# Recurrence step with its outputs in two halves in two PSUM banks, each turned and scanned by one instruction

### Which function is being tuned?

```python
mod = (silu(c) @ wmod).reshape(16, 6, 1, 1024)
sa, ca, ga, sb, cb, gb = mod[:, 0], ..., mod[:, 5]     # ga, gb: magnitude at least 0.25
h = layernorm(x) * (1 + ca) + sa                       # x: 16 x 2048 x 1024, float32
x = x + ga * attn(h)
h = layernorm(x) * (1 + cb) + sb
x = x + gb * ffn(h)        # 1024 -> 4096 -> gelu -> 1024, 8-bit fake-quantized weights + LoRA

def attn(x):               # a recurrence over the 2048 positions
    z = sigmoid(x @ Wg.T + bg)
    h = 0
    for t in range(2048):
        error = x[t] - (h @ Wr.T + br)
        h = d * h + (1 - d) * z[t] * error             # d = sigmoid(decay); y[t] = h
    return (layernorm(y) * ln_w + ln_b) @ Wo.T + bo
```

### What was edited?

The 256 output columns of each column group are split into features of blocks 0 to 3 and 4 to 7. TensorE makes the first half with 32 matmuls of 128 columns into one PSUM bank and signals it, then the second half with 32 more into a second bank. VectorE turns each half with its own instruction, which writes with a stride, and scans it with its own instruction (both batch rows in one scan); the scan writes straight into the history `y_h`, a ring of 384 positions, from which the next step's weights are loaded. The first 16 matmuls of the next step wait for the first half of the state, the others for the second as well. GpSimd's copy is gone. As the second bank is no longer free, the filler goes to other banks, with 4 matmuls in place of 6 and none at some positions. The factor `ga` is no longer multiplied into 16 blocks of Wo at setup, but into the attention output by GpSimd.

```diff
+KA = 4
+K0, KN = (0, KA), (KA, KC - KA)
...
-    def hist_gpsimd(gp, t):
-        h0 = (t // 128 % 3) * YH + (t % 128) * 16
-        gp.wait_ge(s_y, 2 * (t + 1))
...
-        gp.tensor_scalar(y_fm[:, h0:h0 + 16], y_s[:, 32 * (t % 4) + 1:32 * (t % 4) + 32:2],
-                         1.0, None, op0=ALU.mult).then_inc(s_hist, 1)
...
+    def turn_vector(ve, t, h):
+
+        tp = s_tp[:, 64 * K0[h]:64 * (K0[h] + KN[h])].rearrange("p (r k s) -> p k r s", r=32, s=2)
+        ve.wait_ge(s_mb if h else s_ma, t)
+        ve.transpose(tp[:, :, :, 1], ps_sc[:, 512 * h:512 * h + 32 * KN[h]]).then_inc(s_tb if h else s_ta, 1)
+
+    def scan_vector(ve, t, h):
+
+        m, n = 4 * K0[h], 4 * KN[h]
+        y0 = m * RL + t % RL
+        ve.tensor_tensor_scan(y_h[:, y0:y0 + (n - 1) * RL + 1:RL], s_tp[:, 64 * K0[h]:64 * K0[h] + n],
+                              s_cst[:, m:m + n], 0.0, ALU.mult, ALU.add).then_inc(s_yb if h else s_ya, 1)
+
     def step_vector(ve, t):
 
-
-        prev, cur, o = 32 * ((t - 1) % 4), 32 * (t % 4), 512 * (t % 2)
         uv = (t // 128 % 2) * UV + (t % 128) * 32
-        ve.tensor_tensor(s_dec[:], y_s[:, prev:prev + 32], dec2[:], op=ALU.mult)
+        y1 = RL + (t - 1) % RL
+        ve.tensor_tensor(s_dec[:, 1:32:2], y_h[:, y1:y1 + 30 * RL + 1:2 * RL], dec2[:], op=ALU.mult)
         ve.drain()
...
         ve.tensor_tensor(s_cst[:], s_dec[:], uv_st[:, uv:uv + 32], op=ALU.add)
-        if t >= 4:
-            ve.wait_ge(s_hist, t - 3)
-        ve.wait_ge(s_mm, t)
-        ve.transpose(s_tp[:, 16:272], ps_sc[:, o:o + 256])
-        ve.drain()
-        for g in range(2):
-            ve.tensor_tensor_scan(y_s[:, cur + 16 * g:cur + 16 * g + 16],
-                                  s_tp[:, g:g + 241:16], s_cst[:, 16 * g:16 * g + 16],
-                                  0.0, ALU.mult, ALU.add).then_inc(s_y, 1)
+        turn_vector(ve, t, 0)
+        turn_vector(ve, t, 1)
+        ve.wait_ge(s_ta, t)
+        scan_vector(ve, t, 0)
+        ve.wait_ge(s_tb, t)
+        scan_vector(ve, t, 1)
         ve.drain()
...
     def step_tensor(te, t):
-        prev, o = 32 * ((t - 1) % 4), 512 * (t % 2)
-        for k in range(KC):
-            if k == 0:
-                te.wait_ge(s_y, 2 * t)
-            yk = prev + 2 * k + 1
-            for j in range(4):
-                mm = te.matmul(ps_sc[32 * j:32 * j + 2, o:o + 256], y_s[:, yk:yk + 17:16],
-                               wrT[:, k * D + 256 * j:k * D + 256 * (j + 1)],
-                               start=(k == 0), stop=(k == KC - 1), skip_group_check=True)
-                if k == KC - 1 and j == 3:
-                    mm.then_inc(s_mm, 1)
+        for h in range(2):
+            for k in range(KC):
+                if h == 0 and k == 0:
+                    te.wait_ge(s_ya, t)
+                if h == 0 and k == KA:
+                    te.wait_ge(s_yb, t)
+                yk, kb = yrow(k, 0) + (t - 1) % RL, 2 * RL * KN[int(k >= KA)]
+                for j in range(4):
+                    c0 = k * D + 256 * j + 32 * K0[h]
+                    mm = te.matmul(ps_sc[32 * j:32 * j + 2, 512 * h:512 * h + 32 * KN[h]],
+                                   y_h[:, yk:yk + kb + 1:kb], wrT[:, c0:c0 + 32 * KN[h]],
+                                   start=(k == 0), stop=(k == KC - 1), skip_group_check=True)
+                    if k == KC - 1 and j == 3:
+                        mm.then_inc(s_mb if h else s_ma, 1)
...
-    def spare_tensor(te, t):
...
-        for i in range(6):
-            te.matmul(ps_sc[:, o:o + 256], wgT[:, i * 128:(i + 1) * 128], wrT[:, i * 256:(i + 1) * 256],
+    def spare_tensor(te, w, po):
...
+        for i in range(4):
+            te.matmul(o, wgT[:, i * 128:(i + 1) * 128], wrT[:, i * 256:(i + 1) * 256],
                       start=True, stop=True, skip_group_check=True)
```

More of the change, by code:

```diff
@@ L60, in build_program @@
     wgT = A("wgT", [128, KC * D], BF16)
-    woT = A("woT", [128, NB * KC * D], BF16)
+    woT = A("woT", [128, KC * D], BF16)
+    ga_rep = A("ga_rep", [128, NB * D], F32)
     gb_rep = A("gb_rep", [128, NB * D], F32)
@@ L71, in build_program @@
     modc = A("modc", [128, 64], F32)
-    dec2 = A("dec2", [128, 32], F32)
+    dec2 = A("dec2", [128, 16], F32)
     id_b = A("id_b", [128, 128], BF16)
@@ L105, in build_program @@
     lnbb = gb_rep
-    ga_rep, lst_b, rowt = wmodf[:, 0:D], wmodf[:, D:D + 640], wmodf[0:2, 2 * D:4 * D]
+    lst_b, rowt = wmodf[:, D:D + 640], wmodf[0:2, 2 * D:4 * D]
     s_one, s_iota, s_id = S("s_one"), S("s_iota"), S("s_id")
@@ L213, in setup_vector @@
         ve.tensor_scalar(vecs[:, OM:OM + 8], vecs[:, DF:DF + 8], -1.0, 1.0, op0=ALU.mult, op1=ALU.add)
-        for bb in range(2):
-            ve.tensor_copy(dec2[:, 16 * bb + 1:16 * bb + 16:2], vecs[:, DF:DF + 8])
+        for h in range(2):
+            for b in range(NB):
+                d0 = 2 * K0[h] + KN[h] * b
+                ve.tensor_copy(dec2[:, d0:d0 + KN[h]], vecs[:, DF + K0[h]:DF + K0[h] + KN[h]])
         for k in range(KC):
@@ L246, in setup_vector @@
         for k in range(KC):
-            ve.tensor_tensor(woF[:, k * D:(k + 1) * D], woF[:, k * D:(k + 1) * D], ps_p[:, 0:1024],
+            ve.tensor_tensor(woT[:, k * D:(k + 1) * D], woF[:, k * D:(k + 1) * D], ps_p[:, 0:1024],
                              op=ALU.subtract)
@@ L252, in setup_vector @@
             ve.wait_ge(s_gar, b + 1)
-            ve.tensor_copy(ga_rep, ps_p[:, 0:1024])
+            ve.tensor_copy(ga_rep[:, br], ps_p[:, 0:1024])
             ve.tensor_copy(gb_rep[:, br], ps_p[:, 1024:2048])
             ve.drain().then_inc(s_gav, 1)
-            ve.tensor_tensor(bo_rep[:, br], ga_rep, bo_keep[:], op=ALU.mult)
+            ve.tensor_tensor(bo_rep[:, br], ga_rep[:, br], bo_keep[:], op=ALU.mult)
             ve.tensor_tensor(bp_rep[:, br], gb_rep[:, br], bp_keep[:], op=ALU.mult)
-            for k in range(KC):
-                ve.tensor_tensor(woT[:, (b * KC + k) * D:(b * KC + k + 1) * D], woF[:, k * D:(k + 1) * D],
-                                 ga_rep, op=ALU.mult)
             ve.drain()
@@ L380, in build_program @@
         c.__exit__(None, None, None)
-    UV, YH = 4096, 2048
+    UV, RL = 4096, 384
     uv_st = A("uv_st", [128, 2 * UV], BF16)
-    y_fm = A("y_fm", [128, 3 * YH], BF16)
-    y_s = A("y_s", [128, 4 * 32], BF16)
-    s_tp = A("s_tp", [128, 514], F32)
+    y_h = A("y_h", [128, 32 * RL], BF16)
+    s_tp = A("s_tp", [128, 512], F32)
     s_dec = A("s_dec", [128, 32], F32)
@@ L411, in build_program @@
     mxc = h3[:, 4096:4352].bitcast(F32)
-    s_y, s_mm, s_hist = S("s_y"), S("s_mm"), S("s_hist")
+    s_ya, s_yb, s_ma, s_mb = S("s_ya"), S("s_yb"), S("s_ma"), S("s_mb")
+    s_ta, s_tb = S("s_ta"), S("s_tb")
     s_gx, s_gs, s_gv, s_gd, s_gm, s_gn, s_gt, s_ge = (
@@ L434, in yi, with yrow, uv_slots @@
     def yi(k, b):
-        return 8 * b + k
+        h = int(k >= KA)
+        return 2 * K0[h] + KN[h] * b + k - K0[h]
+    def yrow(k, b):
+        return (2 * yi(k, b) + 1) * RL
+    def uv_slots(c, e, s):
+        i, n = 2 * yi(e, 0) + s, 2 * KN[int(e >= KA)]
+        uv3 = uv_st[:, (c % 2) * UV:(c % 2 + 1) * UV].rearrange("p (t x) -> p x t", x=32)
+        return uv3[:, i:i + n + 1:n, :]
     def granules(po):
@@ L552, in main_sync @@
         sy.wait_ge(s_out, 16 * 2 * NCH)
-    def hist_gpsimd(gp, t):
-        h0 = (t // 128 % 3) * YH + (t % 128) * 16
-        gp.wait_ge(s_y, 2 * (t + 1))
-        if t >= 384 and t % 128 == 0:
-            gp.wait_ge(s_wo, 2 * (t // 128 - 2))
-        gp.tensor_scalar(y_fm[:, h0:h0 + 16], y_s[:, 32 * (t % 4) + 1:32 * (t % 4) + 32:2],
-                         1.0, None, op0=ALU.mult).then_inc(s_hist, 1)
     def uv_gpsimd(gp, c, e):
         n = 8 * c + e
-        uv3 = uv_st[:, (c % 2) * UV:(c % 2 + 1) * UV].rearrange("p (t x) -> p x t", x=32)
-        cu = 2 * e
         gp.wait_ge(s_ge, 2 * c + 2)
@@ L571, in uv_gpsimd @@
         gp.wait_ge(s_u, n + 1)
-        gp.tensor_tensor(uv3[:, cu + 1:cu + 18:16, :], hmp[:].rearrange("p (b t) -> p b t", b=NB),
-                         uv3[:, cu:cu + 17:16, :], op=ALU.mult)
+        gp.tensor_tensor(uv_slots(c, e, 1), hmp[:].rearrange("p (b t) -> p b t", b=NB),
+                         uv_slots(c, e, 0), op=ALU.mult)
         gp.drain().then_inc(s_uv, 1)
@@ L589, in att_gpsimd @@
         b, hh, o = i // 2, i % 2, (c % 2) * 2 + i // 2
-        xs = x1[:, o * D + hh * 512:o * D + (hh + 1) * 512]
+        xs, tp = x1[:, o * D + hh * 512:o * D + (hh + 1) * 512], tmpo[:, (i % 2) * 512:(i % 2 + 1) * 512]
         gp.wait_ge(s_att, 4 * c + i + 1)
+        gp.tensor_tensor(tp, tp, ga_rep[:, b * D + hh * 512:b * D + (hh + 1) * 512], op=ALU.mult)
         gp.wait_ge(s_xa, 2 * c + b + 1)
-        gp.tensor_tensor(xs, xs, tmpo[:, (i % 2) * 512:(i % 2 + 1) * 512], op=ALU.add).then_inc(s_wev, 1)
+        gp.drain()
+        gp.tensor_tensor(xs, xs, tp, op=ALU.add).then_inc(s_wev, 1)
     def out_gpsimd(gp, c, i):
@@ L616, in main_gpsimd @@
             for po in range(128):
```

(61 more changed lines are left out.)

### Where does the old version spend its time?

The page is one execution under the profiler, slowest core; times in us unless marked ns, Lnnn a source line. Parts: engine busy times, 40 slices in busy tenths (PEclk is TensorE's granted clock), DMA queues, the critical chain, the costliest instruction groups (busy, mean ns, idle before and its releaser), DMA issues.

```text
span 5187.7 us, 202341 instructions; the slowest of 8 cores (5157.7 to 5187.7 us)
## 1 busy us (share of the span) xinstructions
PE 4414.0 (85%) x81180; PEld 2802.5 (54%) x81180; DVE 2708.3 (52%) x10871; ACT 1379.8 (27%) x2136; POOL 1277.4 (25%) x2672
## 2 busy tenths in 40 slices
PE   6758877888989898888989898888989898988976
PEld 1335554655555565655556565655555565656543
DVE  1457755555555555555455555555555555555510
ACT  1020356222222222222221322222222222322033
POOL 1121223213141313223141313222131413132112
PEclk9889999999999999999999999999999999999988
DMA  7224366130403122131303122221304032221244
GB/s 207 90 82 128 107 203 173 55 104 29 126 23 104 55 76 83 50 93 39 116 23 112 47 83 76 60 83 48 111 21 124 33 94 65 67 81 56 90 139 150
DMA packets 227346, 454.64 MB, mean 88 GB/s; under 512 B 55664, under 2 KB 56304, under 8 KB 223280
## 3 DMA queue, kind: packets, MB, share of 16 engines
q1 hardware_dynamic: 221312, 416.14, 26.3%
q0 software_dynamic: 5104, 25.55, 1.8%
HBM read 407.56 MB, written 33.55 MB: 85 GB/s over the span
## 4 chain that ended last, share of the span: by engine, by line
PE 61%; DVE 15%; issue 7%; DMA 4%; DVEq 3%; ACT 3%; POOLq 1%; ACTq 0%; POOL 0%; SPq 0%
PE ps_sc L1008 38%; PE ps_f L1108 9%; DVE s_tp L740 8%; PE ps_p L1131 8%; DVE y_s L743 5%; DMA xg<-x 2%; PE ps_p L1073 2%; DVEq L746 2%; PE ps_f L1034 2%; PE ps_f L1110 1%; PE ps_f L1076 1%; DVE s_dec L732 1%; ACT sfc L922 1%; DMA h<-W_fc 1%; DVEq L741 1%
## 5 line engine op out<-in xcount | busy, mean ns | idle before, releaser
L1008 PE MATMUL ps_sc<-wrT,y_s 128*2 128x256 bf16 x65504 | 2168.4, 274 | 548.3 <-DVE y_s L743 481.9
L1008 PEld LDWEIGHTS ps_sc<-wrT,y_s 128*2 128x2 bf16 x65504 | 1465.0, 84 | 1286.9 <-issue 1141.9
L740 DVE STREAM_TRANSPOSE s_tp<-ps_sc 128x256 f32<-128x256 f32 x2047 | 921.9, 450 | 1399.1 <-PE ps_sc L1008 1376.9
L560 POOL TENSOR_SCALAR y_fm<-y_s 128x16 bf16<-128x16 bf16 x2048 | 528.3, 258 | 3287.1 <-DVE y_s L743 3247.4
L743 DVE TENSOR_TENSOR_SCAN y_s<-s_tp,s_cst 128x16 bf16<-128x16 f32 x4094 | 648.9, 200 | 161.8 <-issue 13.2
L1155 PE MATMUL ps_sc<-wrT,wgT 128*128 128x256 bf16 x4656 | 644.9, 275 | 0.0
L1108 PE MATMUL ps_f<-actT,wring 128*128 128x256 bf16 x4096 | 535.3, 275 | 17.8 <-ACT sfc L922 16.4
L736 DVE TENSOR_TENSOR s_cst<-s_dec,uv_st 128x32 f32<-128x32 f32 x2047 | 450.5, 220 | 161.6 <-issue 10.6
L732 DVE TENSOR_TENSOR s_dec<-y_s,dec 128x32 f32<-128x32 bf16 x2047 | 437.8, 214 | 182.2 <-issue 9.7
L1131 PE MATMUL ps_p<-wring,h 128*128 128x512 bf16 x2048 | 528.2, 386 | 2.7 <-DMA wring<-wqpr_h 2.7
L1155 PEld LDWEIGHTS ps_sc<-wrT,wgT 128*128 128x128 bf16 x4656 | 392.6, 98 | 210.2 <-issue 173.7
(11 more groups left out here) (186 smaller groups left out, 2544.9 us busy)
## 6 DMA issues: line engine op xcount, KB each, us to landing
wring<-wqfc_h SPq DMA_DIRECT2D x512, 256.0 KB, 3.0
wring<-wqpr_h SPq DMA_DIRECT2D x512, 256.0 KB, 2.9
h<-W_fc SPq DMA_DIRECT2D x64, 512.0 KB, 4.0
h<-W_proj SPq DMA_DIRECT2D x64, 512.0 KB, 4.1
wmodf<-wmod POOLq DMA_DIRECT2D x24, 1024.0 KB, 7.2
xg<-x SPq DMA_DIRECT2D x32, 512.0 KB, 4.0
x<-x SPq DMA_DIRECT2D x32, 512.0 KB, 3.5
out<-x SPq DMA_DIRECT2D x32, 512.0 KB, 3.0
```

The lines of the kernel that those rows point to most:

```text
L560: gp.tensor_scalar(y_fm[:, h0:h0 + 16], y_s[:, 32 * (t % 4) + 1:32 * (t % 4) + 32:2], 1.0, None, op0=ALU.mult).then_inc(s_hist, 1)
L740: ve.transpose(s_tp[:, 16:272], ps_sc[:, o:o + 256])
L1008: mm = te.matmul(ps_sc[32 * j:32 * j + 2, o:o + 256], y_s[:, yk:yk + 17:16], wrT[:, k * D + 256 * j:k * D + 256 * (j + 1)], start=(k == 0) ...
```

### How long did it take before?

| what | value |
|---|---|
| time, median of 3 (range) | 5190.98 us (5186.79 to 5195.63) |
| profiled execution, span of the slowest core | 5187.7 us (cores 5157.7 to 5187.7) |
| TensorE matmul busy / weight load busy | 4414.0 us (85%) / 2802.5 us (54%) |
| VectorE / ScalarE / GpSimd busy | 2708.3 us (52%) / 1379.8 us (27%) / 1277.4 us (25%) |
| step matmuls (L1008), 65504 | 2168.4 us busy |
| TensorE transposes (L1086), 256, 128 columns each | 21.4 us busy, 231 ns each |
| transposes (L740), 2047 | 921.9 us busy, 450 ns each |
| scans (L743), 4094 | 648.9 us busy, 200 ns each |
| GpSimd history copies (L560), 2048 | 528.3 us busy, 258 ns each |
| chain that ended last | 61% TensorE, 15% VectorE, 7% issue |

### What happened to the run time?

The kernel now needs 16.8% more time.

| | before | after |
|---|---|---|
| time, median of 4 | 5193.31 us | 6083.11 us (6068.78 to 6094.33) |
| ratio | | 1.168 (95% interval 1.161 to 1.175), slower |
| profiled span, slowest core | 5187.7 us | 6067.2 us |
| instructions in the profile | 202341 | 331220 |
| TensorE matmul busy | 4414.0 us (85%) | 4402.3 us (73%) |

What follows compares the result with a forecast made beforehand. Outside feed-forward, the latency of one recurrence step was taken as the bound. Savings of 222 us (plain), 76 us (second-layer), 13 us (first-layer) and about 30 us (gate steps, setup), together about 340 us, gave 4850 us, range 4720 to 5100 us.

Steps and rivals of the forecast that it cites:

- The shorter chain: Recurrence step outside feed-forward: overlapped half transpose and next matmuls waiting for the first scan alone save about 0.25 us.
- the estimated 0.30 us: Half transpose after a step's last matmul: 0.30 us instead of 0.45 us for the whole transpose.
- The smaller gains: Feed-forward stage, capped by TensorE's work: first-layer steps gain 0.03 us at most, second-layer steps about 0.17 us.
- 64 narrow matmuls priced at 0.03 us a step: TensorE's matmul phase: 64 matmuls of 128 columns instead of 32 of 256 lengthen it by only some 0.03 us.
- The way to the other side: TensorE: narrow pairs at 22 ns add some 0.45 us per phase, giving about 5,500 us; chance of slower 0.17.

### Why was the prediction wrong?

**Main cause.** The kernel became 890 us slower because each step now has 128 instructions on TensorE for its matmuls instead of 64 (a weight load and a matmul for each of 64 instead of 32), and TensorE's instructions did not come fast enough. They arrive by DMA in packets of 16 KB, 1156 of them against 651; the stops lie multiples of 256 instructions apart. In the changed kernel the fetch starts a median 1.4 us before the stop, about 83 instructions ahead of it, and TensorE goes on a median 2.5 us after the fetch started, 1.4 us after its packet had ended. At 1.4 us for 83 instructions the engine runs dry about 1.1 us too early; with these stops inside steps it lost 966 us, against 10 us before. Splitting the matmuls alone, in the kernel before, took 6040 us (5967 to 6010 us on cores 0 to 3) and brought 760 us of stops; making them wide again in the changed kernel took 5275 us and left 6 us of stops. Some 800 of the 890 us thus hang on the split.

The Trainium skill's page "Runtime: NRT & Kernel Launch", section "Instruction fetch mechanics", tells of refills in 16 KiB blocks of 256 instructions, and the trace agrees, with packets of 16 KB and stops 256 instructions apart. The same section calls the cost of crossing a block mostly hidden. Here that holds for the kernel before, with 13 stops inside steps, and not after, with 793 and a median of 1.2 us: the measurement decides.

**The shorter chain: right where no stop falls.** The forecast was 0.25 us less per step, from a half transpose that overlaps TensorE and a first scan that releases TensorE. A plain step into which no stop falls took 1.88 us (from 2803.50 to 2805.38 us of the trace) instead of 2.12 us, so 0.24 us less. One price in it was off without harm: the half transpose is recorded at 0.41 us and not at the estimated 0.30 us, but the scan behind it starts 0.27 us after it. The smaller gains that the forecast allowed in the feed-forward network are there as well: without a stop and at full clock, first-layer steps take 2.09 us in the median and second-layer steps 1.97 us, both 2.12 us before, so 0.03 us less, as forecast, and 0.15 us less, forecast 0.17 us.

**The step that failed: 64 narrow matmuls priced at 0.03 us a step.** The forecast let the matmul phase grow by 0.03 us, judged from eight full-width matmuls of 128 columns in 0.62 us. As a price of the engine's pace that holds: with the split alone a step without a stop takes 2.13 us instead of 2.11 us. But it priced columns and pairs, never the number of instructions that have to be fetched: eight matmuls are 16 instructions and show nothing of a sustained stream. A stream of 64 pairs per step plus unit or filler, 136 to 146 weight loads and matmuls, wanted one per some 14 ns at the forecast period, where the kernel before used one per some 28 ns in a plain step (76 in 2.11 us). In place of the 0.03 us the stops took 966 us over 2047 steps, 0.47 us per step.

**The way to the other side: right in kind, wrong in cause.** The forecast named, as the strongest way to a slower kernel, that narrow pairs of weight load and matmul could not be sustained, at 0.45 us per step, and meant the pairs' own speed; a slower kernel had a chance of 0.17. That the loss came to 0.47 us per step is luck of the number: the pairs are fast and their supply is short. Its time of 5500 us was too low even by its own price, for it charged mainly the feed-forward steps: 0.45 us in 896 of these and 0.20 us, after the gain, in 890 plain steps would have made some 5770 us (an estimate: 5190 + 403 + 178). With the split alone, plain steps (positions 11 to 35 of a chunk) rose in the mean from 2.17 to 2.51 us, those of the first layer from 2.18 to 2.68 us and of the second from 2.28 to 2.65 us. In the changed kernel the plain ones stand at 2.62 us, but there a part is not the stops': with the matmuls wide again and hardly a stop they still take 2.47 us.

**The other parts: a loss where nothing was counted.** With the matmuls wide again, all that is left of the change (half transposes, scans into the history, no GpSimd copy, other filler) took 5275 us, still 85 us more than the kernel before, though its median plain step is 0.05 us shorter. The forecast had no term for this. At a few positions of each chunk GpSimd's large operations now lie beside VectorE's additions and scans, which then end with them: 1.96 us instead of 0.19 us for one addition. The changed kernel has such steps too: 4.62 and 4.21 us in the mean at positions 15 and 28 of a chunk, 2.11 and 2.15 us before. TensorE stands still meanwhile and comes back at 1.2 GHz; with the wide matmuls some 437 us of the steps' stretch ran at that clock on the profiled core, against 58 us before. Letting GpSimd wait for each step's state, as its copy did, brought some 60 us back and moved the rest to other positions. How the rest divides between GpSimd's additional multiplication, the filler's new places and the lower clock stays open. The clock is not the main cause: with the split alone, core 1 had only 147 us of the steps at 1.2 GHz, and its span was 5966.7 us.

The Trainium skill's page "SBUF — State Buffer", section "SBUF: two separate sides", describes the port pair that VectorE and GpSimd share as an exclusive lock for whole instructions, taken among others by VectorE operations with two SBUF inputs against a GpSimd operation that reads SBUF. The trace agrees with it: VectorE's addition of two SBUF operands, 1.96 us long, ended 0.06 us after GpSimd's.

### What carries over to other kernels?

Before splitting a matmul, count the instructions per period and not the columns alone: splitting keeps the columns and doubles weight loads and matmuls, and a stream that is fine at 76 instructions in 2.11 us may starve at 136, and what an overlap gains (0.24 us per step here) has to be set against the stops (0.47 us). An "issue" wait that falls in the middle of a run of equal matmuls, at a fixed distance in instructions, is the sign; the instruction queue's packets in the DMA table show the same. A helper engine's small per-step job may be a part of what keeps its large jobs out of another engine's way: a wait in each step in place of the copy brought back some 60 us.

### What did the runs show of the hardware?

- An instruction block on TensorE: 256 instructions, fetched in one 16 KB packet, usable a median 2.5 us after the fetch began. That takes no data traffic: between 2803.5 and 2813 us of the changed kernel three packets moved, all of them instructions, and from the start of the first, at 2804.74 us, to TensorE's next matmul at 2807.35 us it was 2.6 us.
- Narrow weight loads and matmuls in four column groups keep nearly the pace of wide ones while the instructions last: 64 pairs in 1.07 us to 1.24 us, where 32 pairs of twice the columns took 1.05 us.
- Half a transpose is not half the time: 413 ns on average for 128 columns with a strided output, against 450 ns for 256 columns; but the scan behind it began 0.27 us after the last transpose's start, before its recorded end (started at 2809.78 us, ended at 2810.19 us, scan at 2810.05 us).

```profile
2809.78 0.41 DVE L734 STREAM_TRANSPOSE s_tp<-ps_sc 128x128 f32<-128x128 f32 x1
...
2810.05 0.50 DVE L740 TENSOR_TENSOR_SCAN y_h<-s_tp,s_cst 128x16 bf16<-128x16 f32 x2
```
